# Seven chunks of 16 to 48 sort batches in place of five of 50, in a graph convolution that sorts its edges on the chip

## The chip, the cores and the metric

The kernel runs on one core of a Trainium2 chip. The metric is the device time of one execution in microseconds (us), lower is better. A profiled execution has its own time and, inside it, the span from its first to its last recorded instruction. Engines are called as in the profile: PE is TensorE (PEld its weight loads), DVE VectorE, ACT ScalarE, POOL GpSimd; SP issues transfers.

## The reference

Two graph convolutions without a nonlinearity between them, then a lookup of 102,400 rows:

```python
def gcn_conv(x, W, b, row, col, num_nodes):     # 25,000 nodes, 250,000 edges
    h = x @ W
    ... # one self loop per node is appended to row and col
    deg = segment_sum(ones, col)
    dinv = rsqrt(maximum(deg, 1.0))
    msg = h[row] * (dinv[row] * dinv[col])[:, None]
    return segment_sum(msg, col) + b
h1 = gcn_conv(emb, W1, b1, row, col, 25000)      # emb 25000 x 64, W1 64 x 128
lookup = gcn_conv(h1, W2, b2, row, col, 25000)   # W2 128 x 64
return lookup[input]                             # input 512 x 200
```

Because nothing nonlinear stands between the layers, the kernel multiplies the weights once (`w12` = W1 W2, `c_rep` = b1 W2), makes one table of 25,000 rows of 64 numbers from the embeddings, and then does two rounds of "gather a row for each edge, add it to the row of the edge's target".

## The kernel before

**Edges become tiles and visits.** The edges lie in 2000 columns of 125. Eight columns are a *sort batch*, 250 in all, and 50 sort batches (`CB`) are a *chunk*, of which there are five (`CHUNKS`). Within a chunk the edges are counting-sorted by their target's *block* (98 blocks of 256 nodes, `NB`), and the sorted list is cut into *tiles* of 128 edges: 391 a chunk, 49 batches of eight (`GB`, 392 with the fill). A *visit* is one (tile, block) pair: as many visits as tiles and up to 97 more, since a block may begin in the middle of a tile. They stand in 61 batches of eight a chunk (`VB`, `CV` = 488 columns), 305 batches in all (`BATCHES`).

**The work of a round.** POOL gathers the 128 table rows of each tile by an indirect DMA (L388), into a ring of 16 batches (`RINGB`). For each visit DVE or ACT makes a one-hot of the targets (L1066; L494 and L498), PE multiplies it twice with the gathered tile (L691) and DVE adds the 256 x 64 result to the block's sums in `acc` (L1076). In a sort batch DVE makes for each column a one-hot over the chunk's visits (`column_onehot`, L1055, 125 x 488), ACT scales the other operand (L487), and PE places the edges with a matmul (L589). Four such column one-hots fit (`TRING`).

**The order of the work** is written out for each engine, with counting semaphores between them:

1. Edge preparation: the two rows of the edge list are loaded by one DMA each, and 13 DVE operations of 125 x 2000 split them into digits.
2. Histogram over (block, lower digit), 250 batches: five rows of 256 by DVE (L867), three by ACT (L453, `BY_SIGN`), eight matmuls.
3. Base numbers: running sums of the counts of all five chunks, the first place of each block, and the list of visits, on DVE (L915 to L998).
4. Sort of chunk 0, 50 batches; beside each, four of the 196 tiles of the embedding product (128 nodes each) are multiplied by `w12`, scaled by `dinv` on DVE and stored to the table (49 stores).
5. Decode of chunk 0: 9 DVE steps and a few matmuls turn the placed numbers into sources and targets.
6. Round 1. Six sort batches of the next chunk alone (`AHEAD`); then the sort batches of the next chunk side by side with the visits of the current one (`both`), in loops of two; then its decode, and the rest of the current chunk's visits alone (`visit_batch`). Chunk 4's visits have no sort beside them.
7. Round 2: the same gathers and the same 305 visit batches from the new table, without a sort. Then the scaled sums are written, and 800 lookups (L421) fetch the output.

A gather batch starts only when its place in the ring is free, which is known from the visits done:

```python
if c * GB + b >= RINGB:
    c0, b0 = divmod(c * GB + b - RINGB, GB)
    done = (r * CHUNKS + c0) * VB + min(b0 + LAG, VB - 1) + 1     # LAG = 13
    pool.wait_ge(visits_multiplied, done * W8 + VISIT_CREDIT)
...
def column_onehot(s, j, b):
    dve.wait_ge(columns_placed, s * W8 + (j + 1 + CREDIT - TRING))
    dve.tensor_scalar(tcol_onehot[E, j % TRING, :], ramp[E, 0:CV], tcol[E, b, j:j + 1], None, ALU.is_equal)...
```

Of the kernel before, what the change touches and what calls it, by code (L numbers as in the profile page):

```python
# [8 lines left out]
I32 = mybir.dt.int32  # L9
ALU = mybir.AluOpType  # L10
# [17 lines left out]
CHUNKS = 5  # L28
W8 = 8
CB = EC // CHUNKS // W8  # L30

GB = -(-(EC // CHUNKS * EP) // (P * W8))
GT = GB * W8
CV = -(-(-(-(EC // CHUNKS * EP) // P) + NB - 1) // W8) * W8
VB = CV // W8
# [8 lines left out]
STEPS = 4  # L45
LOOPED = 11
# [8 lines left out]
TRING = 4  # L55
# [5 lines left out]
TURN = 2  # L61
AHEAD = 6
# [11 lines left out]
SHARE = 4  # L74

# [4 lines left out]
assert NT % ET == 0 and CV <= RW and CB * W8 * CHUNKS == EC and CB + TURN < VB and GROUPS % 2 and (VB - GROUPS) % 2 == 0 and CHUNKS * VB % 2 and NB == HIGH and BN == LOW  # L80
assert OUT_GROUPS * OUT_GROUP == OUT_TILES and OUT_SLOTS * OUT_GROUP <= NT
assert P * NT * RW < CODE * CODE and VB <= GB + LAG and GB == CB - 1 and RANKS <= 512 and W8 % SHARE == 0
assert all(t * RECIPROCAL >> 18 == t // RINGT for t in range(CHUNKS * GT)) and CHUNKS * GT * RECIPROCAL < 1 << 23
assert max(3 * EC, HISTW, CHUNKS * SLOTS) <= RINGT * FEAT - SLOTS and HBUF * HIGH <= 2 * NT and RINGT <= P and CHUNKS * GB * P < 1 << 15
assert CV * P < MARK and MARK // P % RW == 0
assert CB % 2 == 0 and GROUPS == CB - 1 and LOOPED * STEPS + 4 == CB - 2

def dve_rank(k):

    return k - sum(m < k for m in ON_ACT)

def build(nc, r_input, edge_index, embT, W1T, b1, W2, b2, out):

    with ExitStack() as ctx:  # L96
# [3 lines left out]
        def sem(name):  # L100
# [5 lines left out]
        visits_dram = nc.dram_tensor("visits_dram", [2, CHUNKS, P * VP], I32).ap()  # L106

# [5 lines left out]
        rows, cols, bits = (scratch[:, k * EC:(k + 1) * EC] for k in range(3))  # L113
        counts = scratch[:, 0:CHUNKS * SLOTS].bitcast(F32)
# [5 lines left out]
        edge_lo = acc[:, 128:128 + 2 * EC // (2 * FEAT) + 1, :].bitcast(F16).rearrange("p t f -> p (t f)")[:, 0:2 * EC]  # L120
        ramp = sb("ramp", [P, RW], F16)
        zeros_f = scratch[:, RINGW - SLOTS:RINGW].bitcast(F32)
# [9 lines left out]
        lo_half = acc[:, 160:192, :].rearrange("p t f -> p (t f)")[:, 0:EC]  # L132
        ones_f = acc[:, 16:18, :].rearrange("p t f -> p (t f)")
# [3 lines left out]
        late = sb("late", [P, TRING * CV + 2 * W8 * P + 2 * RING * BN], F16)  # L137
        b1_sb = sb("b1_sb", [HID, 1], F32)
        b2_rep = sb("b2_rep", [P, FEAT], F32)
        w12 = sb("w12", [FEAT, FEAT], F32)  # L140
# [5 lines left out]
        seed = sb("seed", [P, CHUNKS, SLOTS], F32)  # L146
        shift = sb("shift", [P, CHUNKS, NB], F32)
        DW = max(CV, CHUNKS * NB)
        dec_all = [sb(f"dec{k}", [P, DW], F32) for k in range(2)]
        dec_i_all = [sb(f"dec_i{k}", [P, DW], I32) for k in range(2)]  # L150
        dec, dec_i = ([d[:, 0:CV] for d in both] for both in (dec_all, dec_i_all))

        tot, endt, tot_i, low = (d[:, 0:CHUNKS * NB].rearrange("p (c n) -> p c n", c=CHUNKS) for d in dec_all + dec_i_all)
        visit_no_i = sb("visit_no_i", [P, VP], I32)
        visit_no = sb("visit_no", [P, VP], F32)
        ended = scratch[:, 0:CHUNKS * VP * NB].bitcast(F32).rearrange(
            "p (c k n) -> p c k n", c=CHUNKS, k=VP)
        blk_f = sb("blk_f", [P, CHUNKS * VP], F32)
        tile_of = sb("tile_of", [P, CHUNKS, VP], F32)
        tile_of_ring = sb("tile_of_ring", [P, CHUNKS, VP], F32)  # L160
        tile_i = sb("tile_i", [P, CHUNKS * VP], I32)
# [13 lines left out]
        source = sb("source", [P, CHUNKS * GT], I32)  # L175
        target = sb("target", [P, CHUNKS * CV], F32)

# [1133 lines left out]
```

## Time and profile before

| what | value |
|---|---|
| median of 3 runs | 9119.08 us (9113.08 to 9126.93) |
| profiled execution: its time / its span | 9122.7 / 9110.8 us |
| mean granted clock of TensorE | 0.624 |
| PE busy | 5545.8 us (61%) |
| PEld busy | 4661.5 us (51%) |
| POOL busy | 4610.6 us (51%) |
| DVE busy | 4058.1 us (45%) |
| ACT busy | 2332.9 us (26%) |

The shares are those of the whole span. In the profile a granted clock of 1.00 stands for 2.4 GHz and 0.50 for 1.2 GHz. POOL's busy time is the time in which it issues indirect DMAs.

### The profile page before, as it was taken

How to read it: one execution, taken by the hardware profiler on the slowest of the kernel's cores; microseconds unless marked ns; L12 is line 12 of the kernel's file. 1: busy time of each engine (PE TensorE's matmuls, PEld its weight loads, DVE VectorE, ACT ScalarE, POOL GpSimd, SP SyncE). 2: the span in 40 equal slices, each digit the busy share in tenths (PEclk: the TensorE clock that was granted, in tenths of full speed). 3: DMA queues.
4: the chain of work that ended last, by engine and by line, in shares of the span. 5: the costliest groups of instructions: out<-in, count | busy, mean ns of one | idle time of the engine just before them, and what ended most of it. 6: DMA issues, size and time to landing. Idle time of an engine off the chain costs nothing. (4 is left out here: it accounts for less than half of the span.)

```text
span 9110.8 us, 134849 instructions
## 1 busy us (share of the span) xinstructions
PE 5545.8 (61%) x27534; PEld 4661.5 (51%) x27535; DVE 4058.1 (45%) x13895; ACT 2332.9 (26%) x6633; POOL 4610.6 (51%) x4739
## 2 busy tenths in 40 slices
PE   7893877777777787675736676676675675710000
PEld 6541655555655565575645566575675575610000
DVE  9872755655565475354424443343343343400000
ACT  8772754655555475300000000000000000000000
POOL 0005255355455635635346546636646646467777
PEclk9996877777777687555555555555555555555555
DMA  0011011011001100101101101101101101111111
GB/s 10 11 40 23 9 19 21 12 20 20 15 17 19 22 12 19 22 22 28 25 16 21 21 15 21 22 14 22 22 14 22 22 20 29 26 46 50 47 46 45
DMA packets 184480, 211.01 MB, mean 23 GB/s; under 512 B 81356, under 2 KB 100182, under 8 KB 184336
## 3 DMA queue, kind: packets, MB, share of 16 engines
q0 software_dynamic: 151040, 154.97, 8.6%
q1 hardware_dynamic: 19040, 41.62, 1.3%
q10 hardware_dynamic: 14256, 12.88, 0.4%
q8 instruction: 44, 0.72, 0.0%
q14 instruction: 100, 0.82, 0.0%
HBM read 163.62 MB, written 45.54 MB: 23 GB/s over the span
## 5 line engine op out<-in xcount | busy, mean ns | idle before, releaser
L388 POOL DMA_INDIRECT scratch<-table,source x3920 | 3759.0, 959 | 4137.5 <-PE ps L691 1854.1
L691 PEld LDWEIGHTS ps<-scratch,late 128*128 128x128 f32 x19520 | 3992.9, 295 | 2010.2 <-issue 1865.2
L691 PE MATMUL ps<-scratch,late 128*128 x19520 | 4016.0, 379 | 1630.6 <-issue 981.8
L1076 DVE TENSOR_TENSOR acc<-acc,ps 128x128 f32 x4880 | 1370.5, 281 | 1840.6 <-issue 865.8
L1066 DVE TENSOR_SCALAR late<-ramp,target 128x256 f32<-128x256 f16 x4148 | 1519.5, 367 | 946.5 <-issue 746.2
L589 PE MATMUL ps<-late 125*128 125x488 f16 x4000 | 1321.1, 421 | 605.9 <-DVE late L1055 376.1
L487 ACT ACTIVATE late<-prt_onehot,scratch 125x128 f16<-125x128 f16 x4000 | 1253.7, 388 | 1133.4 <-remote 657.4
L1055 DVE TENSOR_SCALAR late<-ramp,tcol 125x488 f16<-125x488 f16 x2000 | 688.7, 351 | 793.3 <-remote 641.8
L421 POOL DMA_INDIRECT acc<-lookup,scratch x800 | 847.5, 1059 | 345.0 <-issue 243.7
L561 ACT ACTIVATE acc<-acc,dinv (+1 forms) x196 | 57.5, 340 | 3415.8 <-DVE acc L1076 3344.1
L589 PEld LDWEIGHTS ps<-late 125*128 125x128 f16 x4000 | 421.7, 129 | 709.8 <-DVE late L1055 365.1
L498 ACT ACTIVATE late<-distance,one_col 128x256 f32<-128x256 f16 x732 | 371.7, 508 | 476.2 <-remote 233.9
L494 ACT ACTIVATE distance<-ramp,target 128x256 f16<-128x256 f16 x732 | 362.8, 496 | 12.0 <-issue 6.7
L453 ACT ACTIVATE scratch<-ramp,acc 125x257 f16<-125x257 f16 x750 | 300.4, 498 | 14.1 <-DVE scratch L875 13.9
L589 PE MATMUL ps<-scratch,hi_onehot 125*98 125x265 f16 x2000 | 280.6, 283 | 37.3 <-DVE hi_onehot L867 14.8
L1029 DVE TENSOR_REDUCE place_i<-ps 125x8 int32<-125x784 f32 x250 | 242.2, 969 | 132.7 <-remote 70.9
L589 PEld LDWEIGHTS ps<-scratch,hi_onehot 125*98 125x98 f16 x2000 | 217.3, 125 | 100.7 <-DVE hi_onehot L867 100.4
L867 DVE TENSOR_TENSOR prt_onehot<-ramp,prt 125x512 f16<-125x512 f16 x500 | 208.2, 417 | 28.0 <-issue 22.0
L561 ACT ACTIVATE acc<-acc,dtmp (+1 forms) x196 | 57.5, 340 | 589.1 <-DVE acc L1076 485.8
L867 DVE TENSOR_TENSOR scratch<-ramp,acc 125x1280 f16<-125x1280 f16 x250 | 201.4, 806 | 0.2 <-issue 0.2
L589 PE MATMUL ps<-blk_onehot,before 125*128 125x392 bf16 x500 | 167.1, 427 | 44.3 <-issue 29.8
L589 PE MATMUL ps<-blk_onehot,after 125*128 125x392 bf16 x500 | 137.7, 360 | 50.9 <-issue 37.3
(150 smaller groups left out, 1158.5 us busy)
## 6 DMA issues: line engine op xcount, KB each, us to landing
scratch<-table,source POOLq DMA_INDIRECT x3920
out<-acc SPq DMA_DIRECT2D x40, 640.0 KB
acc<-lookup,scratch POOLq DMA_INDIRECT x800
late<-embT SPq DMA_DIRECT2D x49, 128.0 KB, 2.6
table<-acc SPq DMA_DIRECT2D x49, 128.0 KB, 2.2
table<-acc ACTq DMA_DIRECT2D x49, 128.0 KB
lookup<-acc ACTq DMA_DIRECT2D x49, 128.0 KB
scratch<-edge_index SPq DMA_DIRECT2D x2, 976.6 KB
```

The lines of the kernel that those rows point to most:

```text
L388: pool.indirect_dma_start(out=place, out_offset=None, in_=table[r], in_offset=bass.IndirectOffsetOnAxis(ap=source[:, t:t + 1], axis=0)).th ...
L421: pool.indirect_dma_start(out=out_rows[:, h, k, :], out_offset=None, in_=lookup, in_offset=bass.IndirectOffsetOnAxis(ap=ask_i[:, t:t + 1], ...
L453: act.activation(lo_rows[0:EP, b, j, 0:LOW + 1], ramp[0:EP, 0:LOW + 1], ACT.Sign, bias=lo_half[0:EP, bass.ds(s * W8 + j, 1)], scale=-1.0). ...
L487: act.activation(piece[0:EP, k, j, :], prt_onehot[0:EP, b, j, :], ACT.Copy, scale=digit[k][0:EP, bass.ds(s * W8 + j, 1)]).then_inc(pieces_ ...
L494: act.activation(distance[:, 0:BN], ramp[:, 0:BN], ACT.Abs, bias=target[:, bass.ds(g * W8 + k, 1)], scale=-1.0).then_inc(distances, 1)
L498: act.activation(target_onehot[:, odd * W8 + k, :], distance[:, 0:BN], ACT.Relu, bias=one_col[:, 0:1], scale=-1.0).then_inc(act_onehots, 1)
L589: return pe.matmul(dst, lhsT, rhs, start=False, stop=False, skip_group_check=True)
L691: last = pe.matmul(visit_ps[odd * W8 + k][:, n * FEAT:(n + 1) * FEAT], target_onehot[:, odd * W8 + k, n * P:(n + 1) * P], row, start=True, ...
L867: return dve.tensor_tensor(place.rearrange("p j (w r) -> p j w r", r=2), of_row.rearrange("p (w r) -> p w r", r=2).unsqueeze(1).broadcast_ ...
L1055: dve.tensor_scalar(tcol_onehot[E, j % TRING, :], ramp[E, 0:CV], tcol[E, b, j:j + 1], None, ALU.is_equal).then_inc(tcol_onehots, 1)
L1066: dve.tensor_scalar(target_onehot[:, odd * W8 + k, :], ramp[:, 0:BN], target[:, bass.ds((g - r * BATCHES) * W8 + k, 1)], None, ALU.is_equa ...
L1076: dve.tensor_tensor(dst, dst, visit_ps[odd * W8 + k].rearrange("p (n f) -> p n f", f=FEAT), ALU.add).then_inc(visits_added, 1)
```

## The change

The constants: chunk sizes become a list, and from it follow the tiles, gather batches and visit batches of each chunk; `TRING` doubles.

```diff
-CHUNKS = 5
-CB = EC // CHUNKS // W8
-GB = -(-(EC // CHUNKS * EP) // (P * W8))
-CV = -(-(-(-(EC // CHUNKS * EP) // P) + NB - 1) // W8) * W8
-VB = CV // W8
+SORTED = (16, 24, 32, 40, 48, 48, 42)
+CHUNKS = len(SORTED)
+TILES = [-(-n * W8 * EP // P) for n in SORTED]
+GBS = [-(-t // W8) for t in TILES]
+VBS = [-(-(t + NB - 1) // W8) for t in TILES]
+BATCHES = sum(VBS)
+GT = max(TILES)
+CV = max(VBS) * W8
-TRING = 4
+TRING = 8
-AHEAD = 6
+FIRST_ALONE = 10
+VISITS_AFTER = (0, 2, 4, 4, 8, 10, 2)
+ALONE = sum(SORTED[1:]) - FIRST_ALONE + sum(VISITS_AFTER)
+UNIT = 4
+SPAN = 8
+SCALED = 14
+SPLIT = 112
```

Edge preparation: each row of the list is loaded by two DMAs, of 112 and 13 partitions, and the digits are read as bytes and 16-bit parts of the loaded words, so that four DVE operations of this size are left (`EDGE_STEPS` = 4).

The histogram runs in spans of eight batches. In one batch of eight ACT makes two sign rows and DVE six rows. In the first 25 spans PE also multiplies the embeddings, two nodes' tiles in one matmul of 128 contracted rows (the two halves of the embedding list stand on partitions 0 to 63 and 64 to 127, `w12` twice on the diagonal), and ACT copies the unscaled products to `acc`:

```diff
+def multiply_unit(u):
+    pe.wait_ge(emb_loaded, u * 32 + 32)
+    pe.wait_ge(emb_copied, u + 1)
+    for q in range(UNIT):
+        last = pe.matmul(emb_ps[...], nodes[:, q // BT, q % BT, :], w12[:, :], start=True, stop=True)
+def count_span(i, with_unit):
+    for k in range(SPAN):
+        count_batch(i * SPAN + k, ..., first=BY_ONEHOT + (k == FEW))
+        if with_unit and k == SPAN // 2 - 1:
+            multiply_unit(i)
```

The counts of a chunk go to DRAM and come back on all 128 partitions (`counts_dram`; before, by a matmul with ones). The base numbers become a function of one chunk, 25 DVE operations; its spans of visits are 128 x 4 x 98 instead of 128 x 20 x 98 elements. Chunk 0's are made in the histogram (after span 8), chunk 1's in the sort of chunk 0, chunk c + 1's in the middle of the loop that sorts chunk c:

```diff
+digit_spans(0, COUNTS_SPAN)
+...
+digit_spans(COUNTS_SPAN, BASE_SPAN)
+base_numbers(0)
+...
+digit_spans(BASE_SPAN, BATCHED // SPAN)
...
+half = (end - s) // 4 * 2
+for first, count in ((0, half), (half, end - s - half - 2)):
+    with dve.Fori(0, count // 2) as i:
+        for b in range(2):
+            both(s + first + i * 2 + b, b, g + first + i * 2 + b, b)
+    if first == 0 and more:
+        base_numbers(c + 1)
```

Chunk 0's sort has no embedding product beside it. DVE scales the products by `dinv` in 14 operations of 14 tiles each (`scale_table`), one a sort batch, and SP stores them in 14 DMAs. The lists of visits are stored and loaded chunk by chunk from ACT's queue instead of once from SP's.

Round 1 sorts ten batches alone (in a loop; before, six written out), then runs both sides by side, and after each chunk does `VISITS_AFTER` visit batches alone:

```diff
+for c in range(1, CHUNKS):
+    open_chunk(c)
+    if c == 1:
+        with pe.Fori(0, FIRST_ALONE // 2) as i:
+            for b in range(2):
+                place_batch(s + i * 2 + b)
+    with pe.Fori(0, (end - s) // 2 - 1) as i:
+        for b in range(2):
+            both(s + i * 2 + b, g + i * 2 + b, b)
+    ...
+    turn_sources(c)
+    for k in range(VISITS_AFTER[c]):
+        plain_batch(0, g + k, k % 2)
+visits_alone(0, ALONE, BATCHES - ALONE)
+visits_alone(1, BATCHES, BATCHES)
```

Inside `both` DVE's order is what it was. The gathers' rule is the same with the new lists, over one row of 248 batches (`GATHERS`); tiles of fill are not gathered:

```diff
+for n in range(GATHERS):
+    c = chunk_of(n)
+    ...
+    if n >= RINGB:
+        c0 = chunk_of(n - RINGB)
+        done = r * BATCHES + VB0[c0] + min(n - RINGB - GB0[c0] + LAG, VBS[c0] - 1) + 1
+        pool.wait_ge(visits_multiplied, done * W8 + VISIT_CREDIT)
+    for k in range(real_tiles(n)):
+        gather(gath[:, (n % RINGB) * W8 + k, :], n * W8 + k, batch)
```

By these lists a chunk has 125, 188, 250, 313, 375, 375 and 329 tiles and 28, 36, 44, 52, 59, 59 and 54 visit batches (`CV` = 472). A decode has 7 DVE steps instead of 9. Nodes stand in another order in `acc` and in the tables (block, partition, half), which spares steps in the decode and in the lookup's indices.

## Rows read from the trace of the kernel before

**Rows 1.** Timeline of POOL (start us, us; idle before): first gathers, first lookup.
```profile
730.90 1.14 POOL L388 DMA_INDIRECT scratch<-table,source  x1 [725.89 <-DVE source L1132]
...
4527.97 1.63 POOL L388 DMA_INDIRECT scratch<-table,source  x1 [108.18 <-DMA table<-acc]
...
8002.81 0.95 POOL L421 DMA_INDIRECT acc<-lookup,scratch  x1 [101.34 <-DMA lookup<-acc]
```

**Rows 2.** Busy time by windows (start:end, length, then each engine).
```profile
0.00:20.00 20.00, 0.00 (x0) 0.01 (x1) 4.83 (x5) 8.96 (x7) 4.08 (x19) 1.00 0.35 118
735.00:890.00 155.00, 31.31 (x88) 7.91 (x85) 19.36 (x58) 20.86 (x63) 116.14 (x122) 0.55 0.14 26
947.00:1026.00 79.00, 76.79 (x539) 57.95 (x538) 73.67 (x280) 74.14 (x220) 0.00 (x0) 1.00 0.00 0
1040.00:1400.00 360.00, 265.32 (x1410) 196.18 (x1408) 203.35 (x730) 199.60 (x575) 204.05 (x208) 0.78 0.10 19
5411.00:5479.00 68.00, 68.00 (x321) 68.00 (x320) 40.76 (x160) 0.00 (x0) 3.66 (x4) 0.50 0.01 1
5500.00:5860.00 360.00, 214.19 (x915) 200.63 (x914) 132.31 (x459) 0.00 (x0) 225.28 (x238) 0.50 0.11 22
```

The columns are PE, PEld, DVE, ACT and POOL busy us (instructions), granted clock, DMA share, GB/s.

**Rows 3.** By-form groups of 735:890, 947:1026, 1040:1400 (three) and 5500:5860, in order.
```profile
L1055 DVE TENSOR_SCALAR late<-ramp,tcol 125x488 f16<-125x488 f16 x30 | 10.8, 364 | 92.2 <-remote 85.6 <-PE ps L589 6.6
...
L1055 DVE TENSOR_SCALAR late<-ramp,tcol 125x488 f16<-125x488 f16 x80 | 27.1, 339 | 0.0
...
L589 PE MATMUL ps<-late 125*128 125x488 f16 x418 | 154.0, 458 | 92.2 <-DVE late L1055 64.2 <-issue 27.9
L1055 DVE TENSOR_SCALAR late<-ramp,tcol 125x488 f16<-125x488 f16 x209 | 74.1, 354 | 128.6 <-remote 107.9 <-PE ps L589 14.8 <-issue 5.7
L1076 DVE TENSOR_TENSOR acc<-acc,ps 128x128 f32 x208 | 57.6, 277 | 8.3 <-issue 8.1
...
L1076 DVE TENSOR_TENSOR acc<-acc,ps 128x128 f32 x230 | 65.0, 282 | 128.3 <-issue 87.2 <-PE ps L691 29.2 <-remote 11.9
```

In these groups the columns are engine, operation, output and inputs with their shape, count; busy us and mean ns of one; idle us of the engine just before them and what ended it.

**Rows 4.** Timeline of PE around the end of chunk 0's sort.
```profile
697.91 0.49 PE L589 MATMUL ps<-blk_onehot,before 125*128 125x392 bf16 x2
...
704.49 0.49 PE L589 MATMUL ps<-blk_onehot,before 125*128 125x392 bf16 x2
...
713.31 2.86 PE L589 MATMUL ps<-late 125*128 125x488 f16 x12
...
730.53 0.51 PE L589 MATMUL ps<-blk_onehot,before 125*128 125x392 bf16 x2
...
735.47 0.49 PE L589 MATMUL ps<-blk_onehot,before 125*128 125x392 bf16 x2
```

**Rows 5.** POOL's waits in 5411:5479 (sum, count, longest).
```profile
POOL scratch L388 <- PE ps L691: 84.9, 1, 84.9
```

**Rows 6.** Timeline of DVE at the ends of stages, then by-form groups of the span.
```profile
36.05 0.82 DVE L867 TENSOR_TENSOR scratch<-ramp,acc 125x1280 f16<-125x1280 f16 x1 [0.17 <-issue]
...
338.72 0.55 DVE L867 TENSOR_TENSOR hi_onehot<-ramp,scratch 125x784 f16<-125x784 f16 x1
...
382.52 0.56 DVE L867 TENSOR_TENSOR blk_onehot<-ramp,scratch 125x784 bf16<-125x784 f16 x1
...
L867 DVE TENSOR_TENSOR scratch<-ramp,acc 125x1280 f16<-125x1280 f16 x250 | 201.4, 806 | 0.2 <-issue 0.2
L867 DVE TENSOR_TENSOR hi_onehot<-ramp,scratch 125x784 f16<-125x784 f16 x250 | 137.0, 548 | 0.0
L453 ACT ACTIVATE scratch<-ramp,acc 125x257 f16<-125x257 f16 x750 | 300.4, 498 | 14.1 <-DVE scratch L875 13.9
L915 DVE TENSOR_TENSOR_SCAN seed<-scratch 128x784 f32<-128x784 f32 x5 | 9.0, 1792 | 1.1 <-ACT scratch L477 1.0
L957 DVE TENSOR_TENSOR scratch<-dec,visit_no 128x1960 f32<-128x1960 f32 x1 | 2.2, 2201 | 0.0
L996 DVE TENSOR_TENSOR late<-late,scratch 128x800 f32<-128x800 f32 x1 | 1.0, 991 | 0.0
```

**Rows 7.** DMA issues: the stores of the visit lists (KB each, us to landing).
```profile
visits_dram<-visit_at SPq DMA_DIRECT2D x2, 10.0 KB, 3.4
```

More of the change, by code:

```diff
@@ L274, in build @@
         distances = sem("distances")
-        gathered = [sem(f"gathered_{which}") for which in ("even", "odd", "last")]
+        gathered = [[sem(f"gathered_{which}_{r}") for which in ("even", "odd")] for r in range(2)]
         landed_of = [sem(f"landed_of_{r}") for r in range(2)]
@@ L441, in _ @@
-            act.wait_ge(weights_loaded, 16 * 4)
+            act.activation(digit[0][0:EP, :], rows[0:EP, :], ACT.Copy, bias=1.0).then_inc(edge_step, 1)
+            act.wait_ge(weights_loaded, 16 * 5)
             act.activation(b1_rep[:, :], ones[:, :], ACT.Copy, scale=b1_sb[:, 0:1]).then_inc(b1_spread, 1)
             act.wait_ge(w12_done, 1)
-            act.copy(w12[:, :], w_ps[0:FEAT, 0:FEAT]).then_inc(w12_copied, 1)
+            for h in range(2):
+                half = slice(h * FEAT, (h + 1) * FEAT)
+                act.copy(w12[half, half], w_ps[half, 0:FEAT]).then_inc(w12_copied, 1)
@@ new lines, in both @@
+                column_onehot(s, 2, b)
+                if not last:
+                    cut_places(s + 1, 1 - b)
+                if late:
+                    add_visit(g - 2, 7, odd)
+                column_onehot(s, 3, b)
+                if add:
+                    load_blocks(0, g - 1)
+                target_onehot_of(0, g, 4, odd)
+                if add:
+                    add_visit(g - 1, 0, 1 - odd)
+                if not last:
+                    cast_places(s + 1)
+                column_onehot(s, 4, b)
@@ new lines, in both @@
+                column_onehot(s, 7, b)
+            g = 0
+            for c in range(1, CHUNKS):
+                s, end = SORT0[c], SORT0[c] + SORTED[c]
+                more = c + 1 < CHUNKS
+                if c == 1:
+                    with dve.Fori(0, FIRST_ALONE // 2) as i:
+                        for b in range(2):
+                            sort_batch(s + i * 2 + b, b)
+                    s += FIRST_ALONE
+                    dve.wait_ge(visits_loaded, 16)
+                    for b in range(2):
+                        both(s + b, b, g + b, b, late=False, add=b > 0)
+                    s, g = s + 2, g + 2
+                half = (end - s) // 4 * 2
+                for first, count in ((0, half), (half, end - s - half - 2)):
+                    with dve.Fori(0, count // 2) as i:
+                        for b in range(2):
+                            both(s + first + i * 2 + b, b, g + first + i * 2 + b, b)
+                    if first == 0 and more:
+                        base_numbers(c + 1)
+                g += end - s
+                both(end - 2, 0, g - 2, 0)
+                if more:
+                    seed_ranks(c + 1)
+                both(end - 1, 1, g - 1, 1, last=not more)
+                decode(c)
+                spread_tiles(c)
+                copy_turned(c)
+                for k in range(VISITS_AFTER[c]):
+                    visit_batch(0, g + k, k % 2, alone=False)
+                    if k == 0:
+                        copy_tiles(c)
+                g += VISITS_AFTER[c]
+                dve.wait_ge(visits_loaded, 16 * (c + 1))
```

823 lines of the change are left out of this document (385 added, 438 removed).

## The prediction

> **What bounds the kernel now.** I read the page first for the shares: no engine is above 61% of the span, so the bound has to be looked for stage by stage. Then the timeline, to mark where POOL's first gather of round 1, its first gather of round 2 and its first lookup start: 730.90, 4527.97 and 8002.81 us [rows 1]. The three stretches between and behind them are round 1 (3797 us), round 2 (3475 us) and the lookups (1108 us). Then the busy time by windows inside these stretches, each window chosen so that POOL either gathers or does not [rows 2], and the by-form list of the same windows, to count what was done in them [rows 3].
>
> Three kinds of step make up the rounds, and each has a price without gathers:
> - S, a sort batch alone: 735.47 - 730.53 = 4.94 us; with its embedding product, as in chunk 0, 704.49 - 697.91 = 6.58 us [rows 4].
> - B, a sort batch and a visit batch together: 79 us hold 80 column one-hots, so 10 batches, 7.9 us each. PE is busy 76.79 of 79 us at granted clock 1.00 (2.4 GHz), ACT 74.14, DVE 73.67: nothing is left to fill.
> - V, a visit batch alone: 68 us hold 160 DVE instructions, 16 a batch, so 10 batches, 6.8 us each. PE is busy 68.00 of 68 us, at clock 0.50 (1.2 GHz).
>
> The reader is to see next what a running gather does to these. From 1040 to 1400 us 208 gathers (26 batches of 8) and 26 B take 360 us, though 26 B by themselves would take 205. From 5500 to 5860 us 238 gathers (29.75) and 230 adds (28.75 V) take 360 us, though the V would take 196. PE now idles, and what it waits for before a column product is DVE's one-hot (64.2 us), while DVE stands idle 128.6 us before those same one-hots [rows 3]: DVE goes slowly whenever POOL gathers. The surcharge is (360 - 205) / 26 = 6.0 and (360 - 196) / 29.75 = 5.5 us for each gather batch; I take 5.7. Where nothing gates the gathers, at the start of a round, it is larger: from 735 to 890 us, 122 gathers run and only 30 column one-hots, 3.75 S, are made: (155 - 18.5) / 15.25 = 9.0 us a batch, for the first 16.
>
> Second thing to see: no gather runs for the first 14 visit batches of a chunk. Gather batch n waits until the visits that may read the ring place of n - 16 are done, and that puts batch 16 of a chunk behind the chunk's visit batch 13 (LAG is 13). POOL waits 84.9 us there for PE [rows 5], in the very stretch where PE is full. So the time is a sum: steps, plus a surcharge per gather batch. Tested on before: round 1 is 16 x 9.0 + 229 x 5.7 + 6 S + 194 B + 111 V + 4 decodes of 14.7 = 144 + 1305 + 30 + 1533 + 755 + 59 = 3826 (seen 3797); round 2 is 144 + 1305 + 305 V (2074) = 3523 (seen 3475). Both are within 1.4%.
>
> **What the change does to the count of steps.** A chunk of t tiles needs t + 97 visits, since each of 98 blocks of nodes may begin in the middle of a tile. Two more chunks cost 2 x 97 visits: by the new lists 332 visit batches a round instead of 305, and 1955 gathers instead of 1960. In round 1, 224 of them lie beside a sort batch (was 194) and 108 alone (was 111); 26 sort batches are alone (was 56).
>
> **Step by step**, against the profiled execution's own time of 9122.7 us (span 9110.8; it lies 3.6 above the median of the runs).
>
> 1. Up to the histogram: -15. DVE's thirteen integer passes become four, and the row load is issued straight behind the column load. Now the first histogram operation starts at 36.05 us [rows 6]. If the second load still landed at some 20 us, four passes and the setup (about 6 us) give 26; if both loads went twice as fast, 16. I take the middle, 21. On the load, the row shows a DMA share of 0.35 in the first 20 us [rows 2], which is near 5 of 16 engines. The Trainium skill, DMA: Bandwidth & Descriptors, section "Why a DMA increments its semaphore by 16 and not by 1", says that a DMA is spread over the largest number of engines, up to 16, that divides its outer dimension: 5 for 125 partitions, 16 for the new part of 112. The trace agrees with the first; by that rule this term would be -20, the sum 5 lower.
>
> 2. Histogram and base numbers: -21. DVE sets the pace here, five rows of 256 in 806 ns and 548 ns for the other one-hot [rows 6]; one batch in eight gets a sixth row (+0.16 us, 31 times: +5). The paired embedding products go on PE, and their copies on ACT, which loses 31 sign rows of 498 ns for 25 copies; their cover is DVE's pace. If that cover were gone, 25 copies of up to 1 us would show, +25. Base numbers of chunk 0 move into the histogram: 25 operations, one scan of 1792 ns, five or six of 0.4 to 1 us (a fifth of the present 2201 ns passes each, or less), the rest near 0.2: 9.5 us. With its seeds (1.7) and the short waits for counts at six chunk ends (3) this stage gains +19. Against that, the gap from DVE's last histogram operation to its first sort operation, now 338.72 + 0.55 to 382.52 [rows 6], shrinks from 43.2 to about 3: -40. The counts travel through DRAM and back while at least five spans of 9.8 us are counted, so their landing (3.4 us for the like store [rows 7]) is hidden.
>
> 3. Chunk 0: -222. Fifty S of 6.58 = 329 become 16 x 4.94 = 79, with 14 table scalings of 896 elements (991 ns for 800 elements [rows 6], so 1.1: 15), roots (3.5) and the base numbers of chunk 1 (9.5): 107. The last table store (SP) lies beside the decode.
>
> 4. Decodes: +19. A decode takes 716.17 to 730.90 = 14.7 us of PE's and POOL's waiting [rows 1, 4]; two passes of 0.67 fewer each, seven instead of five.
>
> So the first gather comes 15 + 21 + 222 + 1 = 259 us earlier, at about 472 us.
>
> 5. Round 1's steps: four more S, +20; 30 more B, +237; three fewer V, -20.
>
> 6. Base numbers for chunks 2 to 6, in the middle of a chunk's B: 5 x 9.5 = +48. DVE has 5 us idle in ten B, so little covers them. Below: nothing, if they fall where DVE waits for PE. Above: DVE ran 58 operations in the 155 us of unbroken gathering, 2.7 us each, so 67 a chunk, +334. Mid-chunk gathers are gated, as in the 5.7 price, so I keep near the low end. The stores and loads of visits go from SP's queue to ACT's: three issues a chunk. Behind ACT's wait for the stores stand its one-hots for the next visits, and PE behind those; the stores are issued a whole V earlier than the wait, and land in 3.4 us, so nothing.
>
> 7. Round 2: 27 more V, +184. Nothing hides them: they are the visits without gathers, where PE is full.
>
> 8. Gathers: five fewer a round, 0.6 batches x 5.7: -7 over both.
>
> The lookups (1108 us) do not change: 800 of them, POOL after POOL. The ring of column one-hots grows from 4 to 8 places: 0 (rivals).
>
> Sum: -15 - 21 - 222 + 19 + 20 + 237 - 20 + 48 + 184 - 7 = +223. 9122.7 + 223 = 9346, and 3.6 less for the median: **9342 us**.
>
> One place where unrolled code becomes a loop: the S beside the first gathers (six written out, now ten in a loop). The row shows 3.75 written-out S in 155 us. 
>
> **Rivals.**
> - Gathers set the end. They fill much of a stretch (238 in 360 us), start 259 us earlier, and the added visits would go into PE's idle time beside them (PE 214 of 360 us). Then the 54 added V cost nothing: 9342 - 367 = 8975. It decides as soon as an added V costs under 2.7 us. Against it: the gate lets no gather run beside 14 visits of each chunk, PE is full there, and two more chunks bring two more such stretches. Chance 0.08.
> - The wider ring frees DVE. DVE's idle 128.6 us before 26 batches of column one-hots could be a full ring; gone, a B under gathers would be up to 4.9 us shorter, and some 150 of them lie there. At half of that, -370: 8970; from 1.5 us a B it turns faster. Against: PE waits 64.2 us for those one-hots in the same stretch, so its ring is empty. Chance 0.05.
> - What is outside loops pays more. If base numbers and decodes run at 2.7 us an operation, +287 at most; at half, 9485. Chance 0.10.
> - The pieces with a low bound all come out low (base numbers free, S hidden, added B cheaper): between 9101 and 9200; 0.04, half of it within 0.2% of no change.
>
> **How the numbers follow.** The forecast has 0.73, with its own range of 9215 to 9450: -48 for base numbers at nothing, -31 for hidden S, and the sum's own error of 1.4% on round 1 below; a third of the +287 above. For 8 in 10 I take in the near halves of the last two rivals: 9200 to 9470. About 0.2% (18 us) is what a measurement can tell here. Faster 0.13 (the first two), same 0.02, slower 0.85.
>
> **What would show it.** The first gather near 472 us; round 2, first gather to first lookup, 175 to 190 us longer; seven waits of POOL for PE of 80 us and more in round 2, not five; some 4100 us in round 1. Wrong, if round 2 is not longer, or if B without gathers is off 7.9 us.

## The result

The changed kernel takes 9277.07 us (median of 8 runs, 9271.9 to 9284.21) beside 9121.4 us for the kernel before: a ratio of 1.0173, 95% interval [1.0162, 1.0184]. It is slower, as forecast, by 156 us where 223 were worked out. Its profiled execution took 9275.85 us, with a span of 9265.0 at a mean granted clock of 0.619.

The three marks first: timeline of POOL in the kernel after, first gather of round 1, of round 2, first lookup; they answer to [rows 1].

```profile
458.22 1.25 POOL L440 DMA_INDIRECT scratch<-table,source  x1 [453.57 <-DVE source L1169]
...
4504.54 1.01 POOL L440 DMA_INDIRECT scratch<-table,source  x1 [106.70 <-DMA table<-acc]
...
8156.50 0.94 POOL L473 DMA_INDIRECT acc<-lookup,scratch  x1 [108.08 <-DMA lookup<-acc]
```

The first gather comes 272.7 us earlier (forecast 259). Round 1 takes 4046.3 us instead of 3797.1 (+249.2, forecast +301), round 2 3652.0 instead of 3474.8 (+177.2, forecast +180), the lookups 1108.5 instead of 1108.0. These make +154.2, the difference of the two spans.

Then the stages ahead of the first gather, which answer to [rows 4, 6]: timeline of DVE (first and last histogram operation, first sort operation), then of PE (end of chunk 0's last placing).

```profile
18.58 0.83 DVE L901 TENSOR_TENSOR scratch<-ramp,late 125x1280 f16<-125x1280 f16 x1 [0.35 <-DVE ends_batch L983]
...
337.23 0.55 DVE L901 TENSOR_TENSOR hi_onehot<-ramp,scratch 125x784 f16<-125x784 f16 x1
...
340.84 0.56 DVE L901 TENSOR_TENSOR blk_onehot<-ramp,scratch 125x784 bf16<-125x784 f16 x1
```

```profile
445.29 2.80 PE L648 MATMUL ps<-late 125*128 125x472 f16 x12
```

Busy time by windows, counterparts of [rows 2]: a sort-and-visit stretch without gathers and one with them, a stretch of visits alone without and with. Columns as there.

```profile
2610.00:2665.00 55.00, 52.88 (x378) 40.65 (x377) 51.56 (x196) 52.18 (x156) 0.00 (x0) 1.00 0.00 0
2090.00:2330.00 240.00, 194.00 (x994) 139.07 (x993) 147.13 (x523) 144.48 (x411) 144.07 (x149) 0.77 0.11 20
6352.00:6426.00 74.00, 74.00 (x349) 74.00 (x349) 48.10 (x191) 0.00 (x0) 0.00 (x0) 0.50 0.00 0
5900.00:6260.00 360.00, 218.14 (x947) 206.73 (x946) 132.07 (x474) 0.00 (x0) 220.84 (x234) 0.50 0.11 21
```

The prediction called itself wrong if a sort-and-visit batch (B) without gathers were off 7.9 us. The window from 2610 us holds 56 column one-hots, so seven B of 7.86 us each (by-form list of that window):

```profile
L1094 DVE TENSOR_SCALAR late<-ramp,tcol 125x472 f16<-125x472 f16 x56 | 18.8, 335 | 0.0
```

Nothing of the picture has changed: without gathers PE is full, with gathers it idles. What has changed is how often POOL stands still. Round 2 has seven long waits of POOL for PE, of which [rows 5] showed one of five (timeline of POOL, the gathers that end them; the idle time is in brackets):

```profile
4754.47 0.94 POOL L440 DMA_INDIRECT scratch<-table,source  x1 [92.38 <-PE ps L758]
5037.18 0.95 POOL L440 DMA_INDIRECT scratch<-table,source  x1 [89.88 <-PE ps L758]
5409.72 0.95 POOL L440 DMA_INDIRECT scratch<-table,source  x1 [88.73 <-PE ps L758]
5870.76 0.94 POOL L440 DMA_INDIRECT scratch<-table,source  x1 [85.20 <-PE ps L758]
6431.98 0.94 POOL L440 DMA_INDIRECT scratch<-table,source  x1 [84.93 <-PE ps L758]
7088.95 0.94 POOL L440 DMA_INDIRECT scratch<-table,source  x1 [93.94 <-PE ps L758]
7741.35 0.94 POOL L440 DMA_INDIRECT scratch<-table,source  x1 [89.41 <-PE ps L758]
```

The reader can count round 2 once more in another way: take the time from the first add of one visit batch to that of the next, and ask whether a gather starts in it. Before, 72 visit batches have none (6.35 us each, 457 in all) and 232 have some (12.86, 2984). After, 102 have none (6.40, 653) and 229 have some (12.94, 2963). All 27 added batches, and three more, lie where POOL stands still; the time beside the gathers is what it was. The table behind the experiments has this count for all kernels.

### The profile page after: what moved, and what is told of

It reads as the page before. It is cut to its first block and busy times, and to the rows that moved or that the text cites. A ratio compares the mean times of both kernels' runs of the same rounds, so it can differ in the third digit from the quotient of the medians.

```text
span 9265.0 us, 144311 instructions
## 1 busy us (share of the span) xinstructions
PE 5766.0 (62%) x29086; PEld 4951.1 (53%) x29087; DVE 4288.5 (46%) x14836; ACT 2361.1 (25%) x6689; POOL 4591.1 (50%) x4730
## 5 line engine op out<-in xcount | busy, mean ns | idle before, releaser
L758 PEld LDWEIGHTS ps<-scratch,late 128*128 128x128 f32 x21248 | 4313.8, 293 | 2278.3 <-issue 2133.3
L758 PE MATMUL ps<-scratch,late 128*128 x21248 | 4357.9, 378 | 1818.2 <-issue 1047.4
L1115 DVE TENSOR_TENSOR acc<-acc,ps 128x128 f32 x5312 | 1491.4, 281 | 1956.6 <-issue 1008.9
L1105 DVE TENSOR_SCALAR late<-order,target 128x256 f32<-128x256 f16 x4550 | 1660.2, 365 | 1101.6 <-issue 858.8
L648 PE MATMUL ps<-late 125*128 125x472 f16 x4000 | 1301.4, 414 | 169.2 <-issue 146.4
L1094 DVE TENSOR_SCALAR late<-ramp,tcol 125x472 f16<-125x472 f16 x2000 | 684.0, 345 | 146.7 <-issue 127.0
L648 PEld LDWEIGHTS ps<-late 125*128 125x128 f16 x4000 | 461.5, 136 | 214.2 <-issue 147.0
L550 ACT ACTIVATE distance<-order,target 128x256 f16<-128x256 f16 x762 | 377.1, 495 | 29.3 <-issue 23.5
L506 ACT ACTIVATE scratch<-ramp,late 125x257 f16<-125x257 f16 x719 | 291.0, 503 | 9.6 <-PE ps L648 9.4
L901 DVE TENSOR_TENSOR blk_onehot<-ramp,scratch 125x784 bf16<-125x784 f16 x250 | 140.9, 564 | 285.3 <-remote 198.1
```

The source lines that it names most:

```text
L506: act.activation(lo_rows[0:EP, b, j, 0:LOW + 1], ramp[0:EP, 0:LOW + 1], ACT.Sign, bias=lo_half[0:EP, bass.ds(s * W8 + j, 1)], scale=-1.0). ...
L550: act.activation(distance[:, 0:BN], order[:, :], ACT.Abs, bias=target[:, bass.ds(g * W8 + k, 1)], scale=-1.0).then_inc(distances, 1)
L648: return pe.matmul(dst, lhsT, rhs, start=False, stop=False, skip_group_check=True)
L758: last = pe.matmul(visit_ps[odd * W8 + k][:, n * FEAT:(n + 1) * FEAT], target_onehot[:, odd * W8 + k, n * P:(n + 1) * P], row, start=True, ...
L901: return dve.tensor_tensor(place.rearrange("p j (w r) -> p j w r", r=2), of_row.rearrange("p (w r) -> p w r", r=2).unsqueeze(1).broadcast_ ...
L1105: dve.tensor_scalar(target_onehot[:, odd * W8 + k, :], order[:, :], target[:, bass.ds((g - r * BATCHES) * W8 + k, 1)], None, ALU.is_equal) ...
```

## The experiments

Eleven kernels ran, one of them twice. Where two timed kernels are compared, it is by their ratios to the kernel before, since its median was 9020 to 9129 us on the chips they ran on; a kernel that ran once is compared by its time.

**The ring.**

```diff
-TRING = 8
+TRING = 4
```

> The changed kernel with the ring of column one-hots back at 4 places. Forecast's theory (the ring is worth nothing, PE waits for the one-hots and not the other way round): 9277 us, within 18 us. Rival (the ring is what made a sort-and-visit batch under gathers fall from 13.71 to 13.14 us; 130 of them lie there): 130 x 0.57 = +74, about 9351 us, with those batches back near 13.7 us in the trace.

Measured: 9398.47 us, ratio 1.0295 [1.0278, 1.0312], so the ring is worth 1.2%, 111 us. The rival holds, and even its price is too low. Round 1 takes 4160.9 us instead of 4046.3; round 2 has no column one-hots and does not move (3650.9). The gain lies beside gathers: there the 229 visit batches of round 1 take 3117 us with four places and 3005 with eight, while the 102 without gathers take 816 and 814. A sort-and-visit batch with gathers takes 14.36 us with four places and 13.70 with eight, over 149 of them. The by-form list shows what moved. First the ring of four, 2100 to 2400 us (178 columns; the first 22 us are still without gathers), then the changed kernel, 2090 to 2330 (149 columns), both in the sort of the same chunk:

```profile
L648 PE MATMUL ps<-late 125*128 125x472 f16 x353 | 126.8, 448 | 69.0 <-DVE late L1094 50.2 <-issue 18.6
L1094 DVE TENSOR_SCALAR late<-ramp,tcol 125x472 f16<-125x472 f16 x178 | 61.8, 347 | 96.1 <-remote 66.7 <-PE ps L648 20.3 <-issue 9.1
L1115 DVE TENSOR_TENSOR acc<-acc,ps 128x128 f32 x178 | 49.5, 278 | 6.8 <-issue 6.8
```

```profile
L648 PE MATMUL ps<-late 125*128 125x472 f16 x294 | 106.6, 449 | 13.7 <-issue 12.2 <-DVE late L1094 1.3
L1094 DVE TENSOR_SCALAR late<-ramp,tcol 125x472 f16<-125x472 f16 x149 | 51.4, 345 | 15.4 <-issue 14.3 <-PE ps L648 1.1
L1115 DVE TENSOR_TENSOR acc<-acc,ps 128x128 f32 x149 | 41.6, 279 | 31.4 <-issue 27.1 <-remote 4.0
```

With four places PE waits 50.2 us for one-hots that DVE waits 96.1 us to make, in one and the same stretch. With eight, PE's wait for them is 1.3 us, and DVE's idle time stands in part before the adds. I read both waits together as a queue that is now full, now empty: DVE goes by fits beside gathers, and eight places hold the columns of a whole sort batch. That the ring costs the time is shown by the two runs; how full it was at each moment was not recorded.

**The list of chunks alone.** The histogram's loops were made to end inside a span, the rest is the changed kernel.

```diff
-SORTED = (16, 24, 32, 40, 48, 48, 42)
+SORTED = (50, 50, 50, 50, 50)
-FIRST_ALONE = 10
-VISITS_AFTER = (0, 2, 4, 4, 8, 10, 2)
+FIRST_ALONE = 6
+VISITS_AFTER = (0, 10, 10, 10, 2)
...
-COUNTS_SPAN = 3
-BASE_SPAN = 8
+COUNTS_SPAN = 8
+BASE_SPAN = 13
```

> The changed kernel with everything kept but the list: five chunks of 50, six sort batches alone, visit batches after a chunk 0, 10, 10, 10, 2. Theory (time is steps plus a surcharge per gather batch): round 2 27 visit batches less, -184; round 1 30 sort-and-visit batches less (-237), three more visits alone (+20), 30 more sort batches alone (+148), two base numbers and two decodes less (-20 and -20), five more gathers a round (+7): 8991 us. Rival (added visits hide beside gathers, the time went elsewhere): the visits save nothing, the sort batches alone cost their +148, the base numbers and decodes give 40: about 9385 us.

Measured: 8965.5 us, ratio 0.9823 [0.9807, 0.9839]. The theory's 8991 is 25 us off, the rival's 9385 is out. (Its +7 for five more gathers a round has no ground: both lists gather 1955 tiles a round; without it the sum is 8984.) Seven chunks cost 3.5% (1.0173 - 0.9823), 319 us; all that came with them gains 1.8%.

**Six chunks,** the dose between:

```diff
-SORTED = (16, 24, 32, 40, 48, 48, 42)
+SORTED = (24, 40, 40, 48, 48, 50)
-FIRST_ALONE = 10
-VISITS_AFTER = (0, 2, 4, 4, 8, 10, 2)
+FIRST_ALONE = 16
+VISITS_AFTER = (0, 8, 4, 8, 10, 2)
...
-COUNTS_SPAN = 3
-BASE_SPAN = 8
+COUNTS_SPAN = 4
+BASE_SPAN = 9
```

> The changed kernel with six chunks of 24, 40, 40, 48, 48 and 50, 16 sort batches alone, visit batches after a chunk 0, 8, 4, 8, 10, 2; 319 visit batches a round (332). Theory: round 2 -13 x 6.8 = -88; round 1 14 sort-and-visit batches less (-111), one visit more (+7), 14 sort batches more alone (+69), a base number and a decode less (-20): 9134 us. Rival (the first chunk's size sets the time: gathers start some 40 us later): 9317 us.

Measured: 9152.73 us, ratio 1.0028 [1.0018, 1.0038]; the theory is 19 us off. The first gather comes at 502.9 us, 45 us later than with seven chunks, and the kernel is faster all the same.

**Five chunks with the old ring** leave of the change the work ahead of the gathers and the base numbers. To the edits of five chunks comes:

```diff
-TRING = 8
+TRING = 4
```

> Five chunks of 50 with the ring of column one-hots back at 4 places: what is left of the change is the work ahead of the first gather and the base numbers. Theory (the ring gives 0.6 us to each sort-and-visit batch under gathers, 143 of them, and as little again elsewhere): 8965 + 100 = 9065 us. Rival (the ring pays only beside seven chunks): 8965 us.

Measured: 9072.09 us, ratio 0.9948 [0.9932, 0.9965]. The ring is worth 1.25% here, 114 us. So the change takes apart into three: its other edits -0.5% (-47 us), the ring -1.25% (-114), the seven chunks +3.5% (+319); they make +158 (as successive differences of ratios they have to add up to the whole). The -47 are themselves two: the first gather comes at 632.0 us instead of 730.9, and round 1 is 47 us longer with the same list and ring. Three base numbers of some 10 us are in these 47; the rest was not taken apart.

**Half of the gathers.** With a memset of the ring first, so that what isn't gathered is zero:

```diff
 def real_tiles(n):
     c = chunk_of(n)
-    return min(W8, TILES[c] - (n - GB0[c]) * W8)
+    return -(-min(W8, TILES[c] - (n - GB0[c]) * W8) // 2)
...
+dve.memset(gath[:, :, :], 0.0)
```

> The changed kernel with every gather batch cut to its first half (four of eight tiles; the rows of the other tiles are left out and stand as zeros). Theory (surcharge by the gather): a round now has 232 gated batches of 5.5 us and 16 ungated of 9.0, 1420 us; half of it goes in each round, -1420: 7857 us. Rival A (POOL's own time sets the pace beside the visits): with 5 us of gathers a batch POOL falls below the 6.8 us of a visit batch and the whole surcharge goes: 9277 - 2840 = 6437 us. Rival B (DVE is slow as long as a gather batch is open, however many gathers it has): above 8500 us.

Measured: 6807.89 us, a single run. The price per gather (7857) and rival B fall; rival A (6437) is nearest, 371 us below the measured time. Windows of that kernel, 360 us of round 2, most of them with gathers:

```profile
3700.00:4060.00 360.00, 359.71 (x1687) 359.53 (x1686) 231.35 (x873) 0.00 (x0) 149.06 (x158) 0.50 0.08 14
```

PE is full beside gathers too, at four a batch. So a gather has no fixed price for the visits beside it.

**Six of eight gathers,** by `min(6, ...)` in the same place:

> The changed kernel with six of the eight gathers of every batch (the other two tiles are left out and stand as zeros). Half the gathers took 2469 us off 9277. If the price goes by the gather, a quarter of them takes half of that off: 8040 us. If DVE slows only where POOL gathers nearly without a pause (8 gathers at 1.25 us are 10 us, 6 are 7.5, a visit batch alone takes 6.4 and a sort-and-visit batch 7.9), most of it goes with the first two gathers: visit batches with gathers in round 2 near 8.2 us instead of 12.9, in round 1 near 9.3 instead of 13.1, about 230 of each: 7310 us.

Measured: 8030.25 us, a single run: from eight to six 1247 us, from six to four 1222, with 968 and 982 gathers less. That is 1.29 and 1.24 us a gather, about the distance of two gathers in an unbroken burst (1.25 us in the timeline below). The knee that I expected isn't between six and eight. In round 2 the visit batches with gathers take 12.94, 10.10 and 7.28 us for eight, six and four gathers: down to four it is the gathers that set the time of such a stretch, and then PE.

**The first gathers of a round held back,** on five chunks:

```diff
+                    elif n >= HELD:              # HELD = 3
+                        pool.wait_ge(visits_multiplied, (r * BATCHES + n - HELD + 1) * W8 + VISIT_CREDIT)
+                        pool.sem_inc(waits_passed, 1)
```

> Five chunks of 50, and at the start of each round gather batches 3 to 15 wait for visits too (batch n for visit batch n - 3), so that no burst of 16 batches runs. Theory (an unbroken burst slows DVE more than gathers beside visits): round 1, from the first gather, 58 us and 14 sort-and-visit batches of 13.7 = 250 us instead of 203 + 14 x 7.9 = 314; round 2 11 + 14 x 12.9 = 192 instead of 228: 8865 us. Rival (the burst is work done ahead and costs what it would cost later): 8965 us. Other rival (held gathers come late, PE waits for each landing, 13 batches of some 3 us in each round): 9045 us.

Measured: 8834.74 us, ratio 0.9691 [0.9675, 0.9707]: 1.3% better than five chunks without it, 120 us where 100 were worked out. From the first gather to the first add are 66.7 us instead of 203.2. Neither rival holds: a burst of 16 batches is not work done at the same price.

**Pauses between gathers.** What makes a burst dear is seen in the changed kernel, timeline of POOL and windows of DVE in round 2:

```profile
5901.76 0.94 POOL L440 DMA_INDIRECT scratch<-table,source  x1 [0.30 <-issue]
5906.66 0.94 POOL L440 DMA_INDIRECT scratch<-table,source  x1 [3.96 <-remote]
5907.91 0.94 POOL L440 DMA_INDIRECT scratch<-table,source  x1 [0.30 <-issue]
...
5925.43 0.94 POOL L440 DMA_INDIRECT scratch<-table,source  x1 [0.30 <-issue]
5930.38 1.01 POOL L440 DMA_INDIRECT scratch<-table,source  x1 [4.00 <-PE ps L758]
```

```profile
5903.00:5911.00 8.00, 4.62 (x18) 0.50 0.09 16
5911.00:5919.00 8.00, 1.77 (x6) 0.50 0.13 25
5919.00:5927.00 8.00, 1.08 (x4) 0.50 0.12 25
```

Sixteen gathers run without a pause, then POOL waits 4.0 us for visits. DVE does 18 instructions in the 8 us around the burst's start, then 6, then 4. On top of the held gathers of the kernel before this one:

```diff
                     for k in range(real_tiles(n)):
                         gather(gath[:, (n % RINGB) * W8 + k, :], n * W8 + k, batch)
+                        if k % 4 == 3:
+                            pool.memset(sign_half, 0.0).then_inc(paused, 1)
+                            pauses[0] += 1
+                            pool.wait_ge(paused, pauses[0])
```

> Five chunks with held first gathers, and POOL makes a small memset of its own and waits for it after each fourth gather, some 0.8 us. In the trace DVE runs at full speed for the first 3.5 to 4 us of a burst of gathers and then almost stands until the burst is over. Theory (a short pause lets DVE recover): a batch of gathers takes 10 + 1.6 = 11.6 us and the visit batch beside it as long, where it takes 12.4 (round 2) and 12.9 (round 1) now, 241 and 242 of them: 8835 - 510 = 8325 us, down to 8450 if half is kept. Rival (DVE needs the pause that the end of a burst now gives, and 0.8 us is lost twice a batch): 8835 + 483 x 1.6 = 9610 us.

Measured: 8599.99 us, ratio 0.9529 [0.9513, 0.9545]: the theory's direction, under a third of its size (1.6%, 148 us, for 510). Then with `k % 2 == 1`:

> The same with a pause after every second gather, four a batch, 3.2 us. Theory (with pauses DVE never slows and POOL's pace is the bound): 13.2 us a batch, 8835 + 483 x 0.6 = 9125 us. Rival (nothing recovers): 8835 + 483 x 3.2 = 10380 us.

Measured: 8049.1 us beside 9024.92, a single run. Both expectations fall: POOL is given 980 more pauses and the kernel takes 550 us less. So it was timed once more:

> Five chunks, held first gathers and the pause after every second gather once more, timed in rounds, since its one run (8049 us beside a kernel before of 9025 us) came out 580 us under its rival kernels with other pauses. If that run was typical: a ratio of 0.892 to the kernel before, round 2 near 2970 us with next to no visit batch without gathers. If DVE can settle into more than one rhythm beside the gathers: like the run with seven chunks, with some 30 visit batches without gathers in round 2, 8400 to 8500 us.

Measured: 8044.02 us (8042.9 to 8057.76), ratio 0.8924 [0.8909, 0.8939]. Timeline of POOL and windows in its round 2:

```profile
5004.22 0.94 POOL L443 DMA_INDIRECT scratch<-table,source  x1 [0.30 <-issue]
5005.15 0.34 POOL L469 MEMSET sign_half<- 98x257 f32 x1
5005.76 0.95 POOL L443 DMA_INDIRECT scratch<-table,source  x1 [0.27 <-issue]
```

```profile
5000.00:5360.00 360.00, 263.82 (x1211) 259.61 (x1210) 163.08 (x599) 0.00 (x0) 267.99 (x360) 0.50 0.12 22
```

The memset adds 0.3 us to the gap between two gathers. In 360 us there are 241 gathers, 119 memsets and 599 DVE instructions; the changed kernel's window of the same length had 234 gathers and 474 DVE instructions. What PE waited for in the two windows (by-form lists, the changed kernel first; L400 is SP's wait for the landing of gathers):

```profile
L758 PE MATMUL ps<-scratch,late 128*128 x947 | 218.6, 424 | 140.7 <-DVE late L1105 87.9 <-issue 50.9 <-DVE acc L1115 1.7
L776 PE MATMUL ps<-scratch,late 128*128 x1211 | 264.2, 422 | 95.8 <-SPq L400 55.6 <-DVE late L1123 24.1 <-DVE acc L1133 9.1
```

PE waits less for DVE's one-hots, and now most for the gathers themselves. The waits of POOL in round 2 tell the rest (sum, times, longest; two lines of the changed kernel, two of this one):

```profile
POOL scratch L440 <- PE ps L758: 941.0, 101, 93.9
POOL scratch L440 <- remote: 176.9, 49, 4.2
POOL scratch L443 <- remote: 72.1, 77, 1.2
POOL scratch L443 <- PE ps L776: 57.9, 62, 1.2
```

The longest wait for PE is 1.2 us, where there were seven of 85 to 94 and a hundred in all. Visits keep up with the gathers, a place in the ring comes free at most 1.2 us late, and the stretches without gathers are gone.

**Pauses with seven chunks,** and **a shorter pause after every gather** (`sign_half[:, 0:1]`, five chunks):

> The seven chunks of the change with held first gathers and a pause of POOL after every second gather: the same two edits as in the run with five chunks that took 8049 us (kernel before on that chip: 9025 us). There round 2 has gathers beside all its visit batches but one, so that POOL's pace sets it. The rival of the forecast (gathers set the end, added visits cost nothing) should hold now in round 2: 2968 us again; round 1 starts 172 us earlier and has its 30 more sort-and-visit batches, base numbers and decodes at the old price, +277: 8049 - 172 + 277 = 8154 us. If they hide in round 1 too, 7940 us. If the visits keep their price in both rounds: 8335 us.

Measured: 8638.96 us, ratio 0.9484 [0.9468, 0.95]. All three values are missed, on the slow side. Round 2 takes 3266.2 us, not 2968: 45 visit batches still have no gather. Held gathers and pauses together win 6.9% beside seven chunks and 9.0% beside five, and seven chunks cost 5.6% there. Why visits fall behind more often with them is open.

> Five chunks with held first gathers and a pause after every gather, by a memset of one column (the pause after every second was 0.3 us longer than the usual gap of 0.3 us). If every gap that is a little longer lets DVE go on, DVE never slows: round 2 is paced by POOL (8 x 1.25 and 8 pauses of some 0.15, 12 us a batch, 2970 us) and a sort-and-visit batch beside gathers falls from 12.6 to about 12 us, 166 of them: 8049 - 100 = 7950 us. If the pause is too short to count, as without pauses on this chip: about 8745 us.

Measured: 8679.67 us, ratio 0.9527 [0.9511, 0.9543]: of no more use than a pause after every fourth. Here a gather starts 1.36 us after the last (timeline of POOL in its round 2), so a pause adds 0.1 us:

```profile
5000.13 0.95 POOL L443 DMA_INDIRECT scratch<-table,source  x1 [0.27 <-issue]
5001.08 0.14 POOL L469 MEMSET sign_half<- 98x1 f32 x1
5001.49 0.94 POOL L443 DMA_INDIRECT scratch<-table,source  x1 [0.27 <-issue]
```

The number of pauses doesn't count alone. Whether it is the length of one or their sum in a batch is not shown, since the three kernels with pauses differ in both: two of 0.3 us, eight of 0.1 and four of 0.3, so 0.6, 0.9 and 1.2 us a batch.

**Round 2 of all kernels,** visit batches sorted by whether a gather starts in them, counted from the timelines of adds and gathers:

| kernel | with gathers | without | round 2 |
|---|---|---|---|
| before | 232 x 12.86 = 2984 | 72 x 6.35 = 457 | 3474.8 |
| after | 229 x 12.94 = 2963 | 102 x 6.40 = 653 | 3652.0 |
| after, ring of four | 231 x 12.90 = 2979 | 100 x 6.38 = 638 | 3650.9 |
| six chunks | 229 x 12.96 = 2967 | 89 x 6.35 = 565 | 3567.2 |
| five chunks | 232 x 12.81 = 2971 | 72 x 6.41 = 462 | 3469.3 |
| five, ring of four | 231 x 12.90 = 2979 | 73 x 6.39 = 467 | 3478.8 |
| five, held | 241 x 12.40 = 2988 | 63 x 6.35 = 400 | 3424.1 |
| five, held, pause after 4 | 247 x 11.78 = 2910 | 57 x 6.42 = 366 | 3301.8 |
| five, held, short pause after each | 248 x 11.88 = 2945 | 56 x 6.41 = 359 | 3331.4 |
| five, held, pause after 2 | 303 x 9.69 = 2935 | 1 x 6.73 = 7 | 2968.3 |
| seven, held, pause after 2 | 286 x 10.35 = 2960 | 45 x 6.21 = 280 | 3266.2 |
| after, 6 of 8 gathers | 231 x 10.10 = 2333 | 100 x 6.41 = 641 | 3003.8 |
| after, 4 of 8 gathers | 232 x 7.28 = 1688 | 99 x 6.49 = 642 | 2355.7 |

The column of products is the finding. With all gathers it is 2910 to 2988 us, whether 229 or 303 visit batches lie in it: some 12 us for each of 244 gather batches. What differs between the kernels is what lies outside.

The equal products are not made up alike. In round 2 of the changed kernel POOL waits 625 us in its seven long waits, and 493 us more in the waits named PE and remote. With pauses after every second gather these two make 130 us, and 975 memsets take 334. So there POOL's own work sets the pace, while in the changed kernel 16 gathers and the wait behind them do. That both come to 12 us a batch may be chance; no run tells.

## Why the forecast held, and where it failed

**Up to the first gather.** Edge preparation: 36.05 to 18.58 us, -17.5 (forecast -15). The DMA share of the first 13 us is 0.85 (windows of the kernel after):

```profile
0.00:13.00 13.00, 0.00 (x0) 0.01 (x1) 2.84 (x3) 7.38 (x7) 3.71 (x20) 1.00 0.85 184
```

Before, it was 0.35 over the first 20 us [rows 2]. By the rule that the prediction took from the Trainium skill, DMA: Bandwidth & Descriptors, "Why a DMA increments its semaphore by 16 and not by 1", the part of 112 partitions goes to 16 engines and the old load went to 5; the trace agrees in direction, and the stage's -17.5 is nearer to the estimate of -20 by that rule than to the -10 of a second load still landing at 20 us.

Histogram and base numbers: from the first histogram operation to the first sort operation 322.3 instead of 346.5 us, -24.2 (forecast -21), of which the gap behind the histogram is -40 as forecast and the histogram itself +16 (forecast +19). Chunk 0: 107.3 instead of 333.7 us, -226.4 (forecast -222). Its decode takes 10.1 us instead of 14.7, where 13.4 was worked out.

**Base numbers.** Forecast 9.5 us in the middle of a loop, priced as plain DVE time. Timeline of DVE, first and last of the 25 in chunk 2:

```profile
1034.92 1.78 DVE L934 TENSOR_TENSOR_SCAN dec<-seed,zero_col 128x784 f32<-128x784 uint16 x1
...
1044.57 0.22 DVE L966 SCALAR_TENSOR_TENSOR visit_at<-tile_i,ends_batch,visit_at 128x1 int32<-128x1 int32 x1
```

They take 9.9 us, the sort batch around them 18.0 us and the next 10.1, instead of 7.9 each: 12.3 in all, and no more. But no gather runs there, nor beside three others of the five; a test of the rival is chunk 6 alone, where seven gathers start in the meantime:

```profile
2718.02 1.79 DVE L934 TENSOR_TENSOR_SCAN dec<-seed,zero_col 128x784 f32<-128x784 uint16 x1 [1.10 <-issue]
...
2727.95 0.26 DVE L966 SCALAR_TENSOR_TENSOR visit_at<-tile_i,ends_batch,visit_at 128x1 int32<-128x1 int32 x1
```

These 25 operations take 10.2 us. So the base numbers' half of the rival, 2.7 us an operation, did not come. The decodes beside gathers were not measured by themselves.

**Round 2** came as worked out, +177 for +180, and for the reason given: the added visits lie where PE is full and POOL waits (30 more without gathers, +196, and three fewer beside them, -21).

**The ring is the step that failed.** "The ring of column one-hots grows from 4 to 8 places: 0" stood against 111 us. It was argued from PE's wait of 64.2 us for one-hots [rows 3], which I took to mean an empty ring throughout. The row beside it, DVE idle 128.6 us before the same one-hots, was the other half: read with the two runs, the ring is empty at one time and full at another. The rival had the mechanism, and a third of the gain I gave it; it was set at a chance of 0.05 and did not change the sign.

**So round 1** hides a second error behind this one. With four places, the kernel that the sum in fact priced, it is 363.8 us longer than before, 62 more than the 301 forecast; the ring takes 115 off. That the time fell inside the range is so in part the luck of two errors that go against each other, though the kernel with four places (9398) lies inside it as well. Of the 364, the sort-and-visit batches without gathers give 232 (72 in 618 us instead of 48 in 386, with four of the base numbers in them), visits alone without gathers 26, the stretch up to the first add 21, and all that lies beside gathers 84, with nearly the same number of gathers (1830 and 1832). The sum had a part of these 84, as chunk 6's base numbers and most decodes lie there; what the rest is stays open. With five chunks and the ring of four it is 49, so that much belongs to the other edits and not to the list.

**The surcharge was a wrong picture that gave a right sum.** I had a price of 5.7 us for each gather batch on top of the visits. The runs show a stretch of some 12 us for each gather batch, with the visits inside it, and a second stretch in which POOL stands and visits run alone. As each chunk adds to the second and none to the first, both pictures give the same for this change. They part where gathers are dropped or held: dropping half of them took 2469 us off instead of 1420. The rival "gathers set the end" was right about the first stretch; it fell by the second, as the forecast said of the gate. With pauses gathers do set the end of round 2 in five chunks, and still not in seven.

**Sort batches beside the first burst.** The side sentence on short loops would have had ten of them at 4.94 us. In the burst they are 58.4, 61.8 and 46.4 us apart (starts of DVE's place reduction):

```profile
467.60 0.97 DVE L1068 TENSOR_REDUCE place_i<-ps 125x8 int32<-125x784 f32 x1 [3.77 <-remote]
526.00 0.97 DVE L1068 TENSOR_REDUCE place_i<-ps 125x8 int32<-125x784 f32 x1 [37.33 <-remote]
587.75 0.97 DVE L1068 TENSOR_REDUCE place_i<-ps 125x8 int32<-125x784 f32 x1 [38.73 <-remote]
634.18 0.97 DVE L1068 TENSOR_REDUCE place_i<-ps 125x8 int32<-125x784 f32 x1 [22.71 <-remote]
```

Written out, before the change, they were 58.9, 61.6 and 39.1 us apart. What I drew from the Trainium skill, Runtime: NRT & Kernel Launch, "Instruction fetch mechanics", that short sort batches in a loop inside the held blocks run at 4.94 us beside the gathers, disagrees with these rows; whether a fetch has any part in DVE's slowness, no run here shows.

## What to carry to other kernels

Split a kernel with a gated transfer into the stretch that the transfer sets and the stretch in which it is held, and count which of the two an edit adds to; a price per transfer, read at one density, does not carry to another. Where a producer and a consumer both wait for each other in one stretch, the queue between them may be too short, however clear one of the two waits looks alone; here four places more were worth 1.2%. And every chunk of a tiled list has a fixed cost where the tiles meet the blocks (97 visits here): first ask for fewer chunks (here five beat six and seven; fewer were not tried), then how early the first one is done.

## What the runs showed of the hardware

An engine that issues gathers can hold up DVE by its rhythm rather than by its load. With 16 gathers in a row, 1.25 us apart, DVE does 18 instructions in the 8 us around the start and then 4 to 6 in 8 us; over 360 us it does 474. With 0.3 us more in every second gap it does 599 in 360 us beside as many gathers, though POOL is busy for longer (268 us instead of 221). That kernel is 11% under the one before and the fastest of all that ran (0.8924). Beside the same kernel without pauses (0.9691) the pauses are worth 7.7%; a shorter pause after each gather (0.9527) or the same pause after every fourth (0.9529) is worth 1.6%.

What DVE waits for in a burst no view names ("remote" and "issue" stand there). The instructions themselves are hardly longer: a column one-hot takes 339 ns without gathers and 354 with [rows 3]. The traces also hold DVE's register arithmetic and branches, which count and address in the loops and are not counted as busy. In the changed kernel they take 40 to 71 ns on average where no gather runs (2610 to 2665 us). In its round 2, 1298 of 11,965 take over 300 ns, 932 us in all; in the kernel with pauses after every second gather it is 138 of 11,034, 81 us, and with half of the gathers 128 of 11,965, 77 us. So in round 2 much of DVE's lost time stands in these instructions, and it goes when the pauses come.

Two stretches do not fit a simple rule. In the first burst of round 1 (468 to 634 us) they take 40 to 69 ns on average, and DVE does 44 instructions in 166 us all the same. And the 25 operations of chunk 6's base numbers, which have no register instruction between them, lose nothing beside seven gathers. What holds DVE up is open, and it was not tried apart from the pauses.
